# Score matmuls on the 64 rows of one head, two heads in the row halves of TensorE, and maxima transposed before they are split

## What was changed

The heads are regrouped so that a group of 128 rows holds two heads of the same batch, and the query operand holds both heads with no zero rows, once. Each score matmul (`MAX` and `SC`) contracts the 64 partitions of its own head; in an `SC` set neighbouring matmuls lie in opposite row halves and write different PSUM banks. `QS` becomes two half steps in the one-bank regions, each drained by one copy over all 128 partitions. The maxima are transposed as they are; ScalarE writes the negated, rounded rows, VectorE (`ML`) computes the remainder from the transposed maxima, and each part has its own step for the DMA. A batch's first MAX waits for its own half of the key and query stacks only. The probabilities' layout follows. In the first layer's normalisation (`E`) the token gate is folded into the multiply. The two memsets of zeros are gone. In `ORDER` the other batches are changed as the first shown.

```diff
-ON_DVE = (("KS", 0, 0, 0), ("KS", 1, 0, 0), ("QS", 0, 0), ("QS", 0, 1), ("QS", 1, 0))
-ON_DVE_QS = [e for e in ON_DVE if e[0] == "QS"]
+ON_DVE = (("KS", 0, 0, 0), ("KS", 1, 0, 0), ("QS", 0, 0, 1), ("QS", 1, 0, 1))
...
-    "LD.masks V.0.0 QS.0.0 kp.0.1.0 kp.0.1.1 AB.0 "
-
-    "MAX.0.0.0.0 MAX.0.0.0.1 MAX.0.0.1.0 SG.1 MAX.0.0.1.1 MAX.0.0.2.0 MAX.0.0.2.1 MAX.0.0.3.0 MAX.0.0.3.1 M.0.0 KP.0.1 "
+    "LD.masks V.0.0 QS.0.0.0 QS.0.0.1 kp.0.1.0 kp.0.1.1 AB.0 "
+
+    "MAX.0.0.0.0 MAX.0.0.0.1 MAX.0.0.1.0 SG.1 MAX.0.0.1.1 MAX.0.0.2.0 MAX.0.0.2.1 MAX.0.0.3.0 MAX.0.0.3.1 M.0.0 KP.0.1 ML.0.0 "
...
-        elif kind in ("MAX", "op", "D0", "qp") or kind == "D1" and e[1] < UNITS - 1 or kind == "v" and e[3] == 0:
+        elif kind in ("MAX", "QS", "op", "D0", "qp") or kind == "D1" and e[1] < UNITS - 1 or kind == "v" and e[3] == 0:
...
-        q_op = sb("q_op", [P, 2, GROUPS, Q], F32R)
+        q_op = sb("q_op", [P, GROUPS, Q], F32R)
...
-        m_parts = sb("m_parts", [P, 2, 2, IN_BATCH * QT])
-        m_rows = sb("m_rows", [2 * IN_BATCH * QT, 2, P])
+        m_rows = sb("m_rows", [IN_BATCH * QT, 2, 2, P], F32R)
...
-                if e[0] == "M":
-                    _, l, b = e
+                if e[0] in ("M", "ML"):
+                    part, l, b = ("M", "ML").index(e[0]), *e[1:]
                     n = BATCHES * l + b
-                    wait_free(sp, e)
-                    ft, a = divmod(b, 2)
-                    rows_n = IN_BATCH * QT
-                    for j in range(2):
-                        r = STACK * a + SUM_ROWS + j
-                        load(q_op[r:r + 1, a, IN_BATCH * ft:IN_BATCH * (ft + 1), :].rearrange("p i (t n) -> p (i t) n", n=P).bitcast(F32),
-                             m_rows[rows_n * j:rows_n * (j + 1), n % 2, :], mrow_in[n % 2])
+                    if part == 0:
+                        sp.wait_ge(mhi_ok, n + 1)
+                    else:
+                        wait_free(sp, ("M", l, b))
+                    r = SUM_ROWS + part
+                    load(q_op[r:r + STACK + 1:STACK, 2 * b:2 * b + 2, :].rearrange("p g (t n) -> p (g t) n", n=P).bitcast(F32),
+                         m_rows[:, n % 2, part, :].bitcast(F32), mrow_in[n % 2])
...
-            def stack_queries(l, ft):
-                key = ("QS", l, ft)
-                o = before(key).rearrange("p b (h n) -> p (b h) n", h=2)
+            def stack_queries(l, ft, half):
+                key = ("QS", l, ft, half)
+                o = before(key).rearrange("p (h n) -> p h n", h=2)
                 pe.wait_ge(qlo_ok, 2 * l + ft + 1)
-                for i in range(IN_BATCH):
-                    pe.matmul(o[:, i, :], sel[:, QHI, i, :], q_hi[:, :], start=True, stop=False)
-                    mm = pe.matmul(o[:, i, :], sel[:, QLO, i, :], q_lo[:, :], start=False, stop=True)
+                for j in range(2):
+                    i = 2 * half + j
+                    pe.matmul(o[:, j, :], sel[:, QHI, i, :], q_hi[:, :], start=True, stop=False)
+                    mm = pe.matmul(o[:, j, :], sel[:, QLO, i, :], q_lo[:, :], start=False, stop=True)
...
-                ft, a = divmod(b, 2)
-                return a, IN_BATCH * ft + i
+                g, a = divmod(i, 2)
+                return slice(STACK * a, STACK * (a + 1)), a, 2 * b + g
 
             def max_scores(l, b, i, t):
                 key = ("MAX", l, b, i, t)
-                a, g = head(b, i)
+                half, _, g = head(b, i)
                 o = before(key)
-                if b % 2 == 0 and i == 0 and t == 0:
-
-                    pe.wait_ge(zeros_ok, 2)
-                    wait_free(pe, ("KS", l, b // 2, 0))
-                    wait_free(pe, ("KS", l, b // 2, 1))
-                    wait_free(pe, ("QS", l, b // 2))
-                filled(pe.matmul(o, q_op[:, a, g, t * P:(t + 1) * P], k_op[:, g, :], start=True, stop=True), key)
+                if i == 0 and t == 0:
+                    wait_free(pe, ("KS", l, b // 2, b % 2))
+                    wait_free(pe, ("QS", l, b // 2, b % 2))
+                filled(pe.matmul(o, q_op[half, g, t * P:(t + 1) * P], k_op[half, g, :], start=True, stop=True), key)
 
             def max_rows(l, b):
                 o = before(("M", l, b))
-                n = BATCHES * l + b
-                pe.wait_ge(mparts_ok, n + 1)
-                filled(pe.transpose(o[0:2 * IN_BATCH * QT, 0:P], m_parts[:, n % 2, :, :].rearrange("p j r -> p (j r)"), ident[:, :]), ("M", l, b))
+                for i in range(IN_BATCH):
+                    for t in range(QT):
+                        wait_free(pe, ("MAX", l, b, i, t))
+                n = IN_BATCH * QT
+                filled(pe.transpose(o[0:n, 0:P], max_q[:, l, n * b:n * (b + 1)], ident[:, :]), ("M", l, b))
...
-                    a, g = head(b, i)
-                    mm = pe.matmul(o[:, i // 2, (i % 2) * Q:(i % 2 + 1) * Q], k_op[:, g, kt * P:(kt + 1) * P],
-                                   q_op[:, a, g, :], start=(l == 0), stop=(l == 0 or i % 2 == 1))
+                    half, a, g = head(b, i)
+                    mm = pe.matmul(o[:, a, (i // 2) * Q:(i // 2 + 1) * Q], k_op[half, g, kt * P:(kt + 1) * P],
+                                   q_op[half, g, :], start=(l == 0), stop=(l == 0 or i >= 2))
...
-                    mm = pe.matmul(o[32 * i:32 * i + VW, :], values[:, kt, IN_BATCH * b + i, :], probs[:, s % PROB_SLOTS, i, :],
+                    mm = pe.matmul(o[32 * i:32 * i + VW, :], values[:, kt, IN_BATCH * b + i, :], probs[:, s % PROB_SLOTS, i % 2, i // 2, :],
...
-                    l, ft = a
+                    l, ft, half = a
+                    if e in ON_DVE:
+                        continue
                     wait_full(act, e)
-                    for h in range(2):
-                        half = slice(STACK * h, STACK * (h + 1))
-                        ins = act.copy(q_op[half, h, IN_BATCH * ft:IN_BATCH * (ft + 1), :], view(e)[half].rearrange("p b (h n) -> p (b h) n", h=2))
-                        if e in ON_DVE:
-
-                            ins.then_inc(q_half, 1)
-                            break
-                    else:
-                        drained(ins, e)
+                    g = IN_BATCH * ft + 2 * half
+                    drained(act.copy(q_op[:, g:g + 2, :], view(e).rearrange("p (h n) -> p h n", h=2)), e)
...
-                    drained(act.copy(m_rows[:, n % 2, :], view(e)[0:2 * IN_BATCH * QT, 0:P]), e)
+                    act.activation(m_rows[:, n % 2, 0, :], view(e)[0:IN_BATCH * QT, 0:P], ACT.Identity, scale=-1.0).then_inc(mhi_ok, 1)
...
-                    o = probs[:, s % PROB_SLOTS, :, :].rearrange("p (b h) n -> p b (h n)", b=2)
+                    o = probs[:, s % PROB_SLOTS, :, :, :].rearrange("p b h n -> p b (h n)")
...
-            dve.memset(q_op[STACK:, 0, :, :].bitcast(F32), 0.0).then_inc(zeros_ok, 1)
...
-                src = ident[:, :].rearrange("p (a i d) -> p i a d", a=2, i=IN_BATCH)
+                src = ident[:, :].rearrange("p (i a d) -> p i a d", a=2, i=IN_BATCH)
...
-                    l, ft = a
+                    l, ft, half = a
                     wait_full(dve, e)
-                    half = slice(STACK, 2 * STACK)
-                    ins = dve.tensor_copy(q_op[half, 1, IN_BATCH * ft:IN_BATCH * (ft + 1), :], view(e)[half].rearrange("p b (h n) -> p (b h) n", h=2))
-
-                    ins.then_inc(q_half, 1)
-                    dve.wait_ge(q_half, 2 * (ON_DVE_QS.index(e) + 1))
-                    dve.sem_inc(region_free[uses[e][0]], 1)
+                    g = IN_BATCH * ft + 2 * half
+                    drained(dve.tensor_copy(q_op[:, g:g + 2, :], view(e).rearrange("p (h n) -> p h n", h=2)), e)
...
-                    col = IN_BATCH * QT * b + QT * i + t
+                    col = IN_BATCH * QT * b + IN_BATCH * (i % 2) + QT * (i // 2) + t
...
-                    if (i, t) == (IN_BATCH - 1, QT - 1):
-
-                        n = BATCHES * l + b
-                        mine = max_q[:, l, IN_BATCH * QT * b:IN_BATCH * QT * (b + 1)]
-                        if n >= 2:
-
-                            wait_full(dve, ("M", (n - 2) // BATCHES, (n - 2) % BATCHES))
-                        for m in maxima[-2:]:
-                            wait_free(dve, m)
-                        dve.tensor_scalar(m_parts[:, n % 2, 0, :].bitcast(F32R), mine, -1.0, None, ALU.mult).then_inc(mhi_ok, 1)
-                        dve.wait_ge(mhi_ok, n + 1)
-                        dve.scalar_tensor_tensor(m_parts[:, n % 2, 1, :].bitcast(F32R), mine, -1.0, m_parts[:, n % 2, 0, :], ALU.mult, ALU.subtract).then_inc(mparts_ok, 1)
+                elif kind == "ML":
+                    l, b = a
+                    n = BATCHES * l + b
+                    key = ("M", l, b)
+                    dve.wait_ge(mhi_ok, n + 1)
+                    drained(dve.scalar_tensor_tensor(m_rows[:, n % 2, 1, :], view(key)[0:IN_BATCH * QT, 0:P], -1.0,
```

(21 more changed lines are left out.)

## What the kernel has to compute

```python
# layer 0 (with rotary embedding; keys masked by context_mask) and layer 1 (pair mask)
attn = einsum('bhld,bhkd->bhlk', q, k) * HEAD_DIM ** -0.5
attn = where(mask, attn, -inf)          # layer 1: NEG = -1e9
attn = softmax(attn, -1)
out  = einsum('bhlk,bhkd->bhld', attn, v) @ Wp.T + bp
# the whole:
x = x + tanh(g_xattn[0]) * xattn0(layernorm(x), ctx)
x = x + tanh(g_ffn[0])   * binarized_ffn(layernorm(x))
x = x + tanh(g_xattn[1]) * xattn1(layernorm(x), ctx)
x = x + tanh(g_ffn[1])   * (shared_ffn(layernorm(x)) + top2_of_8_experts(layernorm(x)))
```

## The kernel as it stood

| what | value |
|---|---|
| median of 3 runs | 203.22 us (203.13 to 204.21) |
| span of the profiled execution, slowest core | 203.1 us (cores 197.2 to 203.1) |
| TensorE busy | 165.1 us, 81% |
| VectorE, ScalarE, GpSimd busy | 126.7, 86.7, 87.4 us |
| chain that ended last, by engine | PE 38%, DVE 23%, DMA 13%, issue 11%, ACT 5% |

### Profiler output for the unedited kernel

One profiled execution on the slowest core, in us unless ns is written; L12 is line 12 of the kernel. 1 busy time (PEld: TensorE's weight loads), 2 busy tenths in 40 slices (PEclk: granted clock), 3 DMA queues, 4 the chain that ended last, 5 costly groups with the idle time before them and its releaser, 6 DMA issues.

```text
span 203.1 us, 2968 instructions; the slowest of 8 cores (197.2 to 203.1 us)
## 1 busy us (share of the span) xinstructions
PE 165.1 (81%) x1035; PEld 115.1 (57%) x1035; DVE 126.7 (62%) x295; ACT 86.7 (43%) x127; POOL 87.4 (43%) x64
## 2 busy tenths in 40 slices
PE   7568258699899699789597889769999939996994
PEld 2155143258554465479474557425565529996993
DVE  4255555977869841567973786867810253798884
ACT  2021704015874577259305654324667333423440
POOL 8012480009995495453629904605800011432450
PEclk9859957579999999999969999999999988999999
DMA  5999406000026007071060000051000000000001
GB/s 100 294 194 305 157 0 207 2 2 3 0 79 237 0 8 254 3 200 59 0 211 0 0 0 2 0 142 72 1 5 0 0 0 3 0 0 5 0 0 52
DMA packets 9022, 13.19 MB, mean 65 GB/s; under 512 B 816, under 2 KB 5296, under 8 KB 9008
## 3 DMA queue, kind: packets, MB, share of 16 engines
q1 hardware_dynamic: 9008, 13.01, 22.0%
HBM read 12.68 MB, written 0.26 MB: 64 GB/s over the span
## 4 chain that ended last, share of the span: by engine, by line
PE 38%; DVE 23%; DMA 13%; issue 11%; ACT 5%; SPq 4%; POOL 3%; POOLq 1%; DVEq 0%
DMA stage<-in_w1T 7%; PE ps L477 5%; PE ps L499 5%; DVE sq L1134 4%; PE ps L515 4%; SPq L321 4%; DMA stage<-in_units 4%; DVE junk L1024 3%; PE ps L493 3%; PE ps L398 3%; PE ps L458 3%; DMA q_op<-m_rows 2%; DVE q_lo L994 2%; DVE m_parts L1035 2%; DVE hid_hi L1087 2%
## 5 line engine op out<-in xcount | busy, mean ns | idle before, releaser
L477 PE MATMUL ps<-k_op,q_op 128*128 128x512 f32 x64 | 29.1, 486 | 2.7 <-DVE max_q L1024 1.3
L499 PE MATMUL ps<-q_op,k_op 128*128 128x256 f32 x128 | 24.0, 312 | 2.5 <-DMA q_op<-m_rows 1.9
L1024 DVE CUSTOM_DVE_ANT_0 junk<-ps,m_key 128x512 bf16<-128x512 f32 x32 | 21.5, 689 | 6.6 <-PE ps L477 6.1
L1024 DVE CUSTOM_DVE_ANT_0 junk<-ps,m_add_q 128x512 bf16<-128x512 f32 x32 | 21.1, 689 | 6.0 <-PE ps L477 5.9
L499 PEld LDWEIGHTS ps<-q_op,k_op 128*128 128x128 f32 x128 | 18.5, 189 | 7.0 <-DMA q_op<-m_rows 2.4
L813 ACT ACTIVATE probs<-ps 128x1024 f32<-128x1024 f32 x16 | 16.3, 1025 | 13.7 <-PE ps L499 13.6
L1249 POOL TENSOR_TENSOR hid<-sq,hid 128x512 fp32r<-128x512 f32 x9 | 11.6, 1288 | 20.5 <-ACT hid L885 20.5
L477 PEld LDWEIGHTS ps<-k_op,q_op 128*128 128x128 f32 x64 | 12.1, 195 | 14.2 <-DVE max_q L1024 9.3
L515 PE MATMUL ps<-probs,values 128*17 128x256 f32 x256 | 18.5, 383 | 0.1
L813 ACT ACTIVATE probs<-ps,key_bias 128x1024 f32<-128x1024 f32 x16 | 17.0, 1117 | 2.9 <-PE ps L499 2.9
L1219 POOL TENSOR_TENSOR rstd<-var_e,consts 128x2 f32<-128x2 f32 x4 | 2.9, 715 | 32.0 <-DVE var_e L911 32.0
(11 more groups left out here) (160 smaller groups left out, 361.9 us busy)
## 6 DMA issues: line engine op xcount, KB each, us to landing
stage<-in_units SPq DMA_DIRECT2D x5, 1024.0 KB, 7.0
stage<-in_w1T SPq DMA_DIRECT2D x1, 1024.0 KB, 13.5
stage<-in_w2T SPq DMA_DIRECT2D x1, 1024.0 KB, 15.6
w_att<-in_l_wk SPq DMA_DIRECT2D x2, 256.0 KB, 4.0
ctx_t<-in_ctxT SPq DMA_DIRECT2D x1, 512.0 KB, 6.5
rope_keys<-in_tab_k SPq DMA_DIRECT2D x1, 512.0 KB, 8.4
w_att<-in_l_wq SPq DMA_DIRECT2D x2, 256.0 KB, 8.5
w_att<-in_l_wv SPq DMA_DIRECT2D x2, 256.0 KB, 8.6
```

The lines of the kernel that those rows point to most:

```text
L477: filled(pe.matmul(o, q_op[:, a, g, t * P:(t + 1) * P], k_op[:, g, :], start=True, stop=True), key)
L499: mm = pe.matmul(o[:, i // 2, (i % 2) * Q:(i % 2 + 1) * Q], k_op[:, g, kt * P:(kt + 1) * P], q_op[:, a, g, :], start=(l == 0), stop=(l == ...
L1024: drained(dve.tensor_tensor_reduce(junk[:, len(maxima) % 2, :], view(e), mask, 1.0, LOWEST, ALU.add, ALU.max, max_q[:, l, col:col + 1]), e)
```

## Timing with the edit

The kernel now needs 5.1% more time.

The changed kernel takes 214.01 us (212.93 to 215.14, 5 runs) against 203.13 us before; the ratio is 1.0509, 95% interval 1.0457 to 1.056. The forecast was 198.5 us.

What follows compares the result with a forecast made beforehand. TensorE's chain was taken to bound the score-and-value stages of both attentions, VectorE's maxima the stages between. Savings of 2.7 + 1.2 + 0.5 + 0.3 = 4.7 us off 203.2 gave 198.5 us, range 195.0 to 202.5.

Steps and rivals of the forecast that it cites:

- the maxima's matmuls gain nothing: MAX matmuls, in stages bounded by VectorE's maxima at 0.69 us each: each matmul is alone and shorter, so no saving.
- both stages that it quoted: In the two attentions, where score groups and weighted values alternate: TensorE nearly full, 14.71 and 15.25 of 16 us busy.
- The score sets: 32 sets of four score matmuls, 0.47 us each: overlapping heads save a little over a third, 2.7 us.
- The other side: Attentions: 0.1 us pauses at some 64 form switches, loads hiding overlap, late low part: 206 us; slower given 0.12.
- the transfer of maxima: Transfer on the chain of waits, 5.08 us: stays, since the same large weight load follows it.
- The smaller terms: Savings outside the score matmuls: query copies 1.2 us, maxima split 0.5 us, first layer's gate multiply 0.3 us.
- The query copies: Two 1.24 us casts on the chain, half as many columns a partition: some 0.6 us each, 1.2 us saved.
- the split of the maxima: Before the maxima's transpose, 1.17 us in one instance: leaves the chain, but low part follows later; 0.5 us saved.
- the gate multiply: Second gate multiply in the first layer's normalisation: goes, saving 0.3 us.

## Looking back

### Why the prediction was wrong

**The main cause.** The kernel is slower because its MAX matmuls work on half of TensorE's rows, and in the stretches where VectorE paces them the granted clock then falls from 2.4 to 1.2 GHz. A core spent 51.2 us of its span at the lower clock, 27.3 before (medians over the cores). The stretch from first MAX to first SC grew from 10.4 to 15.4 us in layer 1 and from 18.5 to 23.4 us in layer 0, together 9.9 us; the median core's span grew by 8.4 us (200.4 to 208.8), the slowest core's time by 10.9. With the MAX matmuls alone put back on all 128 rows (each then sums the two heads of its group) the kernel took 202.96 us, against 204.03 for the kernel before on that chip; with SC alone put back it took 212.2; and the kernel before with MAX on half rows, and nothing else changed, took 218.02 against 203.88. What the runs point to is how much of the array works, not how long TensorE is busy: in the 6 us from the first MAX of layer 1 TensorE was busy 4.75 us with half rows and lost the clock, 4.57 us with full rows and kept it. Giving the idle half a useless matmul of the same length, in the same time, kept the clock in that stretch on six of eight cores where all eight had lost it. Two still lost it, so that part is shown for most cores only.

The Trainium skill, "TensorE: Matmul & The Clock Gate", section "What's actually happening", says that the gate goes by how busy the PE has been recently. The two stretches of 4.75 and 4.57 busy us disagree, if busy is meant by time: the busier one lost its clock.

**The step that failed** is "the maxima's matmuls gain nothing: each is alone, and VectorE takes longer than they do". It read a matmul off the bottleneck as one that costs nothing, and took TensorE's clock, 1.00 in both stages that it quoted, as given. The matmuls gained nothing, and they took away the clock of what TensorE did next, which is on the path: in layer 1 the key stacks and the values (7.00 of 7 us busy at 0.53), in layer 0 the first score sets as well. The rows read showed the clock only where TensorE is nearly full; the clock row of the page before has tenths of 5 and 7 from 25 to 46 us, around the first MAX matmuls of layer 0 (from 32.4 us on that core), and that was the sign that such stretches have little to spare.

**The score sets** were to give 2.7 us, a little over a third of what a full overlap of two heads would save (a set of four matmuls in 0.24 us instead of 0.47). They show no gain: 202.96 us with SC on half rows, 202.43 with SC on full rows, MAX on full rows in both. (That comparison is a little harsh on them: a full-row MAX behind a half-row set is one more change between half-row and full-row matmuls, and starts 0.968 us after the set's mask, 0.915 with both on full rows, 0.877 with both on half rows.) The overlap itself is real; matmuls of the two halves start 3 to 4 ns apart (start times read from the trace):

```
start us   after the matmul before   instruction (changed kernel, core 0)
162.702    +0.226                    mask, 128 rows
163.009                              weight load for the next
163.011    +0.309                    SC, 64 rows
163.013                              weight load for the next
163.014    +0.003                    SC, 64 rows
163.118                              weight load for SC at 163.233
163.121                              weight load for SC at 163.237
163.233    +0.219                    SC, 64 rows
163.237    +0.004                    SC, 64 rows
163.443    +0.206                    PV
```

And such a pair takes the time of one matmul: ScalarE's exponentials, which wait for the end of a set, start 0.319 us after the last pair does, and 0.317 us after the last single matmul of a full-row set (medians over 120 sets of layer 1 in each kernel). The gain goes in two places ahead of it. First, the set waits for the mask to leave: it starts 0.309 us after the second mask matmul, where before the set's second matmul came 0.333 us after it, so that the first had its turn at about 0.215 (an estimate, 0.333 less the 0.118 at which full-row matmuls follow each other): 0.09 us. Second, the pairs start 0.219 us apart and not 0.118. The rows of the loads show where that lies: the second pair's loads lead their matmuls by 0.116 us, as those of a full-row set do from its second on, but the first pair's lead by 0.002 us, in all 128 sets of layer 1; no load of the first pair was done ahead while the mask still ran. That this load is the 0.10 us is read from these rows and was not tested by a run. What is left is 0.035 us a set (from the mask's start to the exponentials 1.080 us instead of 1.115), where two turns of 0.118 us were there to be saved.

The Trainium skill, "TensorE: Matmul & The Clock Gate", section "Why this matters for your kernels", says that small-contraction matmuls in distinct row groups run concurrently and start within 4 ns of each other; the trace agrees (0.003 and 0.004 us). The Trainium skill, "TensorEngine Tiling (Array Packing)", section "Key Properties", says that a change of tiling mode drains TensorE; the trace agrees in kind, with about 0.09 us here (0.309 less 0.215).

**The other side** that was named, pauses at changes between half-row and full-row matmuls and a low part of the maxima that arrives late, gave 206 us. (Its 64 pauses of 0.1 us are 6.4 us; on 203.2, less the 2.0 of the other terms, that is 207.6.) The pauses exist, but with the useless matmul in the other half, and every change of form still there, layer 1's stretch is 12.6 us on the cores that kept the clock, 1.1 us over that with MAX on full rows. The low part was not late: no wait of TensorE for the transfer of maxima is left in the trace, on any core.

**The smaller terms.** The query copies shrank as forecast, from 1.24 to 0.69 us on VectorE and 0.59 us on ScalarE. But the two half steps now take the one-bank regions that the maxima use, and TensorE waited 2.7 us in two places for VectorE to clear one (0.6 to 2.8 us over the cores):

```profile
PE ps L444 <- DVE max_q L1011: 2.7, 2, 2.1
```

(The changed kernel's waits of TensorE: line, what it waited for, total us, times, longest.) With all score matmuls on full rows and the clock as before, the stretches to the first SC were still 20.0 and 11.2 us instead of 18.5 and 10.4; that this wait is the cause was not tested. The transfer of maxima, 5.08 us on the chain before and forecast to stay, left it: the kernel before has this row in the same view, the changed kernel none like it.

```profile
PE ps L499 <- DMA q_op<-m_rows: 1.9, 1, 1.9
```

Layer 1 from first SC to last PV fell from 33.5 to 30.8 us, and to 31.0 with full rows, so this gain is the rest of the change's. In sum, with all score matmuls on full rows 202.43 us against 204.03 on the same chip: 1.6 us off, where the forecast had 2.0 of its 4.7 us for these terms. That the two are close is luck in part, since the transfer that was to stay left the path and the stretches ahead of it grew. The 0.5 us for the split of the maxima and the 0.3 us for the gate multiply were not measured by themselves.

### What to carry to other kernels

A matmul that another engine paces can still hold up TensorE's clock: halve the rows that it works on, with the same number of matmuls and the same busy time, and what follows it on the path may run at half speed. So look at the granted clock in the stretches where TensorE waits, not only where it is full, and try a smaller matmul there by itself. That two matmuls in two row halves take the time of one is not yet a gain: here a set kept 0.035 us of it, because it waited for the full-row matmul ahead of it to leave and its first weight loads were not done ahead. So count the changes of form, and read the time from the work before a set to the work behind it.

### What the hardware showed that was not expected

Rows without work cost clock: MAX on 64 instead of 128 rows, with nothing else changed, made the kernel before slower by a ratio of 1.0616 (1.0525 to 1.0707), with a granted clock of 0.52 on core 0 in the 7 us after the first five of layer 1's MAX stretch. The granted clock differs from core to core for one program: in the profiled execution of the changed kernel cores had a mean clock of 0.847 to 0.900 and spans of 212.2 to 204.6 us, and over its 5 runs the span of a core follows its clock (40 pairs, correlation -0.90), down to 197.2 us at 0.948. Rows that only multiply by zero count as work for it: in the kernel before half of each query operand's rows are zero, and in layer 1's stretch it kept the clock on all eight cores, where the same values on 64 rows alone lost it on all eight.
